# A graph network's second attention pass: the sum of weights as a product of its own, and SP's loads ahead of its store

## The chip, the cores and the metric

The kernel runs on one core of a Trainium2 chip. The metric is the device time of one execution in microseconds. The engines are named as in the profile: PE (matrix products; PEld is its loading of the stationary operand, which can overlap products), DVE, ACT, POOL, and SP, which here only issues DMAs.

## What is computed

Four graph layers follow each other over 6250 nodes with 256 features and 100000 edges sorted by destination, each with a residual sum and a layer norm. The second is a graph attention network of two attention layers; its second layer, with a single head of 64 features, is what the change touches:

```python
def _gat_layer(x, src, dst, W, a_src, a_dst, b, num_nodes):
    H, C = a_src.shape
    h = (x @ W).reshape(num_nodes, H, C)
    al_s = jnp.einsum('nhc,hc->nh', h, a_src)
    al_d = jnp.einsum('nhc,hc->nh', h, a_dst)
    logits = jax.nn.leaky_relu(al_s[src] + al_d[dst], 0.2)
    alpha = _segment_softmax(logits, dst, num_nodes)
    msg = h[src] * alpha[:, :, None]
    out = jax.ops.segment_sum(msg, dst, num_segments=num_nodes)
    return out.reshape(num_nodes, H * C) + b
...
h = jax.nn.relu(_gat_layer(x, src, dst, W1, att_src1, att_dst1, b1, num_nodes))
h = _gat_layer(h, src, dst, W2, att_src2, att_dst2, b2, num_nodes)
return h @ Wf + bf
```

The softmax over the edges of a node is a sum of `exp(...) * h[src]` divided by the sum of `exp(...)`. The kernel forms both sums over the edges and divides once per node.

## The kernel before

`attention_pass` (L1075) runs twice, once for each attention layer. Edges come in 784 tiles of 128. A loop takes 16 of them (`RING`), so there are 49 loops; the first three are written out (`WITHIN` is 2) and 46 run in a hardware loop. A loop has four batches of four tiles, and two halves of eight tiles, each half with a PSUM bank of its own.

For a tile, POOL gathers the 128 rows of the sources (L1127). DVE forms the exponents of a batch (L1302 to L1309), ACT takes the exponentials (L1178 into PSUM, L1182 for keeping), and DVE makes the tile's matrix of ones for the destinations (`onehots`, L1329) and multiplies the rows by their weights (L1334). PE then multiplies rows and `onehots` (L1258, in `multiply`): the rows are the stationary operand, the 128 columns of `onehots` stream. Each product of this kernel is in fp32 and shows as two records. After a half, DVE adds the bank to the sums of a window of nodes (`add`, L1343).

In the second layer (`inside` is true) the weight of a destination isn't laid out beforehand. SP loads a row of destinations to all partitions (`dst_row`, 512 KB, L1145) and the shares of a window of nodes (L1147); DVE compares (`from_window`, L1319, in `turned_onehots`), and PE brings the shares to the edges with eight products for a half (`shares`, L1239), each with a stationary operand of 128 columns and one streamed column.

The second layer has one head, and there `folded` is true: ACT writes the kept weights into column 64 of the gathered rows, and the product has 65 columns (`lanes`), the last of which adds up the weights. In the first layer, with four heads, `folded` is false: the weights lie in `edge_weight`, and a third product, of 4 columns, adds them up beside the two of 128 columns.

Finished blocks of 128 nodes are closed within the loops by `SecondAttentionBlock`, each step at a fixed place of an engine's program. PE: `pe_third` (L1037, L1038) of the earlier block after tile 2, `shares` after tile 3, `pe_first` (L851, L852) after tile 7, `shares` after tile 11, `pe_second` (L863) after tile 13. DVE: batch 0, `turned_onehots`, `add`, `dve_divide` (L939, L944), batches 1 and 2, `turned_onehots`, `dve_late` (L1065, L285 to L290), `dve_invert`, `add`, batch 3, `dve_later` (to L305). ACT: `act_own`, the exponentials with `act_left` (L900), `act_clear` (L890, L892) and the root (L277) among them, and copies of indices for POOL (L1186).

What follows is fixed by semaphores. POOL may gather into a tile's place when its product of the loop before is done. DVE's batches 2 and 3 read the shares of the second half. SP's load of half `n` waits until the shares that read the same buffer are done. SP's store of a normalised block waits for `normal_ready`, and DVE's `dve_late` of the next block waits for that store (`kept`).

```python
pe.wait_ge(s.exponent_ready, i * batches + (n - 1) * per_half)   # shares
sync.wait_ge(s.shared, i * 2 + (n - 1))                          # load_half
dve.wait_ge(s.kept, b * 16 + 16)                                 # dve_late
```

Of the kernel before, what the change touches and what calls it, by code (L numbers as in the profile page):

```python
# [261 lines left out]
class Normalised:  # L262
# [5 lines left out]
    def __init__(self, nc, g, sbuf):  # L268
        self.nc, self.g = nc, g
        self.stats, self.mean = sbuf("stats", [P, 6]), sbuf("mean", [P, 2])  # L270
        self.spread, self.root = sbuf("spread", [P, 1]), sbuf("root", [P, 1])
        self.inverse, self.square = sbuf("inverse", [P, 1]), sbuf("square", [P, 1])
        self.normal = sbuf("normal", [P, g.features])
# [517 lines left out]
class AttentionBlock:  # L791
# [5 lines left out]
    def __init__(self, nc, g, sbuf, psum, own, features, heads, feature_bias, rectify):  # L797
        self.nc, self.g, self.own, self.features, self.heads = nc, g, own, features, heads
        self.chunks = math.ceil(features / P)
        self.width = features // self.chunks  # L800
        self.feature_bias_dram, self.rectify = feature_bias, rectify
        self.own_rows, self.own_scaled = sbuf("own_rows", [P, features]), sbuf("own_scaled", [P, self.chunks * P])
        self.own_weight, self.feature_bias = sbuf("own_weight", [P, heads]), sbuf("feature_bias", [self.width, 2])
        self.sums, self.left = sbuf("sums", [self.width, self.chunks, P]), sbuf("left", [self.width, self.chunks, P])
        self.turned = psum("turned")
        self.spread, self.product = psum("spread"), psum("product")

        self.folded = heads == 1
        self.lanes = self.width + 1 if self.folded else self.width
        if not self.folded:  # L810

            self.weights = self.spread[:, self.chunks * P:(self.chunks + 1) * P]
            self.weight_sum = sbuf("weight_sum", [heads, P])
        self.inverse = sbuf("inverse", [self.width if self.folded else heads, P])
        self.selector = sbuf("selector", [self.lanes if self.folded else heads, self.chunks, self.width])
        self.turned_copy = sbuf("turned_copy", [self.lanes, self.chunks, P])
# [258 lines left out]
def attention_pass(nc, g, table, kind, inside, **fields):  # L1075
# [6 lines left out]
    with ExitStack() as stack:  # L1082
        sbuf, psum = tiles_of(stack, nc)
        ends = kind(nc, g, sbuf, psum, own=table, **fields)
        features, heads, chunks, width = ends.features, ends.heads, ends.chunks, ends.width
# [24 lines left out]
        with phase(nc, "index_ready", "issued", "landed", "onehot_ready", "summed", "added", "cleared", "scaled",  # L1110
# [6 lines left out]
            @block.gpsimd  # L1117
            def _(pool):
                with pool.Fori(0, loops) as i:
                    for k in range(RING):  # L1120
                        if k % HALF == 0:
                            pool.wait_ge(s.index_ready, i * 2 + (k // HALF + 1))
                        if k % BATCH == 0:

                            pool.wait_ge(s.summed, i * batches + (k // BATCH + 1))
                            pool.sem_inc(s.issued, 1)
                        nc.gpsimd.indirect_dma_start(  # L1127
                            rows[:, k, :], None, table,
                            bass.IndirectOffsetOnAxis(ap=index[:, k:k + 1], axis=0),
                        ).then_inc(gathered[k], 16)  # L1130

            @block.sync
            def _(sync):
                def load_half(i, n):

                    if not inside:
                        return
                    h = n % 2
                    base = sync.value_load(g.half_base[0:1, bass.ds(i * 2 + (n + 1), 1)], min_val=0,
                                           max_val=(g.blocks - 1) * P)  # L1140
                    if not (isinstance(i, int) and 2 * i + n < 2):

                        sync.wait_ge(s.from_window_ready, i * 2 + (n - 1))
                        sync.wait_ge(s.shared, i * 2 + (n - 1))
                    sync.dma_start(dst_row[:, h, :], g.dst_flat[0:1, bass.ds(i * (RING * P) + n * (HALF * P), HALF * P)]  # L1145
                                   .to_broadcast([P, HALF * P])).then_inc(row_loaded[h], 16)
                    sync.dma_start(window_share[:, h, :],  # L1147
                                   table[bass.ds(base, P), features + heads:features + 2 * heads],
                                   allow_slow_non_contiguous=True).then_inc(share_loaded[h], 16)

                for n in range(2):
                    load_half(0, n)
                ends.sync_begin(sync, s)
                for n in range(2, 4):
                    load_half(0, n)
                for i in range(WITHIN + 1):
                    if i == WITHIN:
                        ends.sync_own(sync, s, 0)
                    load_half(i, 4)
                    load_half(i, 5)  # L1160
                with sync.Fori(WITHIN + 1, loops - 1) as i:
                    ends.sync_own(sync, s, i - WITHIN)
                    load_half(i, 4)
                    ends.sync_store(sync, s, i - (WITHIN + 1))
                    load_half(i, 5)
                for b in range(loops - 1 - WITHIN, g.blocks):
                    if b < g.blocks - 1:
                        ends.sync_own(sync, s, b)
                    ends.sync_store(sync, s, b - 1)
                ends.sync_store(sync, s, g.blocks - 1)  # L1170
                ends.sync_end(sync, s)
# [117 lines left out]
            def _(dve):  # L1289
# [58 lines left out]
                def turn(i, b=None, late=None):  # L1348
                    _, base = nc.values_load_multi_w_load_instructions(
                        g.half_base[0:1, bass.ds(i * 2, 2)], engines=[mybir.EngineType.DVE], min_val=0,  # L1350
                        max_val=(g.blocks - 1) * P, skip_runtime_bounds_check_because="a destination, or clamped")
                    base = list(base)
                    batch_of(i, 0)
                    turned_onehots(i, 2)
                    add(1, base[0], i * batches + batches, i * 2 + 1)
                    if late is not None:
                        ends.dve_divide(dve, s, late)
                    batch_of(i, 1)
                    batch_of(i, 2)
                    turned_onehots(i, 3)  # L1360
                    if late is not None:
                        ends.dve_late(dve, s, late)
                    if b is not None:
                        ends.dve_invert(dve, s, b)

                        dve.wait_ge(s.cleared, b + 2)
                    add(0, base[1], i * batches + (batches + HALF // BATCH), i * 2 + 2)
                    batch_of(i, 3)
                    if late is not None:
                        ends.dve_later(dve, s, late)  # L1370
# [1692 lines left out]
```

## Time and profile before

| | us |
|---|---|
| median of 3 runs | 8287.77 (8281.36 to 8289.04) |
| the profiled execution's own time | 8285.0 |
| its span, from the first instruction to the last | 8282.4 |
| PE busy in the span | 6037.8 (73%) |
| POOL busy in the span | 5768.3 (70%) |

Busy time is counted per engine; a busy PE is not a PE at its peak. The granted clock is the share of TensorE's 2.4 GHz that it was given; in these rows it has two levels, 0.5 (1.2 GHz) and 1.0. The first attention pass lies at about 2070 to 3130 us of the span, the second at about 3130 to 4220 us.

### The profile page before, as it was taken

The numbers are of one execution on the slowest core, as the hardware profiler recorded it, in microseconds if no ns is written. First come the engines' busy times: TensorE is split into PE (matmuls) and PEld (weight loads), VectorE is DVE, ScalarE is ACT, GpSimd is POOL, SyncE is SP. The second block draws the span as 40 slices with busy tenths as digits, with TensorE's granted clock in tenths as the row PEclk, the third lists the DMA queues.
The fourth block names the chain that finished last, engine by engine and source line by source line (L and its number), as shares of the span: only waits on it lengthen the run. The fifth ranks groups of instructions, "written<-read, shape, count | busy, mean of one in ns | idle before, by whom it ended". The sixth has DMA issues, their size and how long they took to land. (4 is left out here: it accounts for less than half of the span.)

```text
span 8282.4 us, 131522 instructions
## 1 busy us (share of the span) xinstructions
PE 6037.8 (73%) x30082; PEld 4685.0 (57%) x30082; DVE 3532.1 (43%) x13640; ACT 1573.3 (19%) x5156; POOL 5768.3 (70%) x5577
## 2 busy tenths in 40 slices
PE   3777777672788886787756666677777777777877
PEld 2444444471555555666655555566666666656665
DVE  3444444352666655555543333222222222233333
ACT  2333333220122221222212222100000000000000
POOL 4788888502777766777757777577776777767776
PEclk9888888786999995555569899788787877877676
DMA  7777777532444433333323333333343343334433
GB/s 232 143 115 115 115 115 113 103 117 76 107 116 117 116 96 79 83 82 81 84 84 119 117 117 119 95 118 117 118 118 107 117 118 118 117 106 117 118 118 105
DMA packets 530538, 925.56 MB, mean 112 GB/s; under 512 B 134472, under 2 KB 362234, under 8 KB 527866
## 3 DMA queue, kind: packets, MB, share of 16 engines
q0 software_dynamic: 330704, 676.12, 35.0%
q1 hardware_dynamic: 199722, 248.23, 9.5%
q8 instruction: 35, 0.57, 0.0%
q14 instruction: 77, 0.63, 0.0%
HBM read 731.08 MB, written 192.85 MB: 112 GB/s over the span
## 5 line engine op out<-in xcount | busy, mean ns | idle before, releaser
L711 PE MATMUL bank<-onehots,rows 128*128 128x128 f32 x12544 | 2521.6, 348 | 918.8 <-DMA rows<-gcn_rows,index 578.8
L711 PEld LDWEIGHTS bank<-onehots,rows 128*128 128x128 f32 x12544 | 2067.8, 241 | 1365.4 <-DMA rows<-gcn_rows,index 734.3
L655 POOL DMA_INDIRECT rows<-gcn_rows,index x2352 | 2232.7, 949 | 813.5 <-issue 656.1
L1127 POOL DMA_INDIRECT rows<-gat_rows,index x1568 | 1510.2, 963 | 641.2 <-issue 401.4
L1450 POOL DMA_INDIRECT support<-rows,index x784 | 1215.1, 1550 | 281.1 <-DMA support<-rows,index 154.7
L1258 PE MATMUL bank<-onehots,rows 128*128 128x128 f32 (+1 forms) x4704 | 947.6, 339 | 325.1 <-DVE rows L1334 324.8
L1258 PEld LDWEIGHTS bank<-onehots,rows 128*128 128x128 f32 (+1 forms) x4704 | 721.0, 202 | 526.1 <-issue 334.1
L655 POOL DMA_INDIRECT rows<-norm,index x784 | 742.9, 948 | 296.7 <-issue 224.8
L742 DVE TENSOR_SCALAR onehots<-iota,half_offset,edge_values 128x128 f32<-128x128 f32 x3136 | 856.3, 359 | 168.2 <-issue 98.0
L752 DVE TENSOR_TENSOR acc<-acc,bank 128x256 f32 x396 | 165.4, 418 | 1360.0 <-PE bank L711 1360.0
L1543 PE MATMUL cross_bank<-same_source,onehots 128*128 128x128 f32 x1568 | 373.9, 326 | 422.5 <-DVE same_source L1599 422.5
L1543 PEld LDWEIGHTS cross_bank<-same_source,onehots 128*128 128x128 f32 x1568 | 342.4, 228 | 531.7 <-issue 302.7
L1534 PE MATMUL rows_bank<-x_window,cross 128*128 128x256 f32 x1568 | 610.3, 479 | 20.0 <-ACT cross L1518 19.8
L676 ACT COPY index<-source 128x8 int32 (+1 forms) x392 | 77.4, 197 | 2138.8 <-DMA rows<-gcn_rows,index 1710.9
L1597 DVE TENSOR_SCALAR onehots<-iota,half_offset 128x128 f32<-128x128 f32 x784 | 241.7, 308 | 364.4 <-PE counts_bank L1549 279.3
L1534 PEld LDWEIGHTS rows_bank<-x_window,cross 128*128 128x128 f32 x1568 | 264.3, 211 | 225.6 <-issue 191.0
L1509 ACT COPY rows<-rows_bank 128x256 f32<-128x256 f32 x784 | 292.1, 373 | 483.0 <-PE rows_bank L1534 294.1
L1329 DVE TENSOR_SCALAR onehots<-iota,half_offset 128x128 f32<-128x128 f32 x1568 | 363.1, 303 | 8.9
L1549 PE MATMUL counts_bank<-onehots,values 128*3 128x128 f32 x1568 | 340.5, 305 | 0.0
L1239 PEld LDWEIGHTS share_bank<-window_share,from_window 128*128 128x128 f32 x1584 | 310.4, 299 | 14.3 <-DVE from_window L1319 14.3
L1334 DVE TENSOR_TENSOR rows<-rows,weight_bank 128x1024 f32<-128x1024 f32 (+1 forms) x392 | 318.2, 812 | 0.0
L1996 POOL DMA_INDIRECT scratch<-a_dst,first_edge x50 | 48.7, 973 | 379.6 <-PEq L45 364.7
(279 smaller groups left out, 6360.1 us busy)
## 6 DMA issues: line engine op xcount, KB each, us to landing
dst_row<-in_dst_flat SPq DMA_DIRECT2D x100, 512.0 KB
source_row<-in_src_flat SPq DMA_DIRECT2D x99, 512.0 KB, 4.9
rows<-gcn_rows,index POOLq DMA_INDIRECT x2352, 2.8
support<-zeros POOLq DMA_DIRECT2D x16, 1632.0 KB, 31.9
support_rows<-support SPq DMA_DIRECT2D x40, 640.0 KB, 7.7
rows<-gat_rows,index POOLq DMA_INDIRECT x1568, 2.7
gcn_rows<-out SPq DMA_DIRECT2D x150, 128.0 KB, 1.9
own_rows<-gcn_rows SPq DMA_DIRECT2D x150, 128.0 KB
```

The costliest lines, as they stand in the source:

```text
L655: nc.gpsimd.indirect_dma_start(rows[:, k, :], None, table, bass.IndirectOffsetOnAxis(ap=index[:, k:k + 1], axis=0),).then_inc(gathered[k], 16)
L711: done = nc.tensor.matmul(by_chunk(banks[h])[:, c, :], rows[:, k, c * P:(c + 1) * P], onehots[:, k, :], start=first and c == 0, stop=final ...
L742: made = nc.vector.tensor_scalar(onehots[:, k, :], g.iota[:], g.half_offset[:, tile], weights[:, 0, tile], ALU.is_equal, ALU.mult)
L1127: nc.gpsimd.indirect_dma_start(rows[:, k, :], None, table, bass.IndirectOffsetOnAxis(ap=index[:, k:k + 1], axis=0),).then_inc(gathered[k], 16)
L1239: done = nc.tensor.matmul(share_banks[h][:, k, :], from_window[:, h, k, :], window_share[:, h, :], start=True, stop=True)
L1258: done = nc.tensor.matmul(to, left, onehots[:, k, :], start=first and c == 0, stop=final and c == chunks - 1)
L1329: made = nc.vector.tensor_scalar(onehots[:, k, :], g.iota[:], g.half_offset[:, bass.ds(i * RING + k, 1)], None, ALU.is_equal)
L1334: nc.vector.tensor_tensor(here, here, weight_bank[:, batch, :, :].unsqueeze(3) .to_broadcast([P, BATCH, heads, share]), ALU.mult).then_inc ...
L1450: nc.gpsimd.indirect_dma_start(support[k % COPIES], bass.IndirectOffsetOnAxis(ap=index[:, k // HALF, k % HALF:k % HALF + 1], axis=0), rows ...
L1534: nc.tensor.matmul(rows_bank[k % 2][:, 0:g.features], cross[:, k % BUFS, :], x_window[:, k // HALF, :], start=True, stop=True).then_inc(s. ...
L1543: nc.tensor.matmul(cross_bank[k % 2][:, 0:P], onehots[:, b, :], same_source[:, b, :], start=True, stop=True)
L1549: nc.tensor.matmul(counts_bank[k // HALF][0:3, 0:P], values[:, k // HALF, k % HALF, :], onehots[:, b, :], start=(k % HALF == 0), stop=(k % ...
```

## The change

For every attention layer `folded` becomes false. In the second layer the kept weights then go to `edge_weight`; each tile has a product of 64 columns and one of a single column (`z_sums`); DVE adds up the sums of weights by an instruction of its own (L1345); `pe_first` gets a product for the block's own weight (L848); the reciprocal moves from `dve_divide` to `dve_invert` (L928, L931), where it is of the sums of weights and no longer of what `pe_second` has spread; `pe_second` spreads the inverse. In the looped part of SP's program both halves' loads now stand ahead of the store.

```diff
-        self.folded = heads == 1
+        self.folded = False
         self.lanes = self.width + 1 if self.folded else self.width
         if not self.folded:
...
                 with sync.Fori(WITHIN + 1, loops - 1) as i:
                     ends.sync_own(sync, s, i - WITHIN)
                     load_half(i, 4)
+                    load_half(i, 5)
                     ends.sync_store(sync, s, i - (WITHIN + 1))
-                    load_half(i, 5)
```

PE in the looped part of the second pass, from the shares behind tile 3 to the first step, before; `share_bank` takes the shares and `bank` the sums of a half:

```order
L1239 MATMUL share_bank_16314<-window_share,from_window 128x1 x8
L1249 REGISTER_ALU
L1258 MATMUL bank_16315<-onehots,rows 65x128 x4
L851 MATMUL turned<-identity,own_scaled 128x128
L852 ISA
L852 MATMUL turned<-acc,identity 128x128
```

The same place now:

```order
L1239 MATMUL share_bank_16316<-window_share,from_window 128x1 x8
L1249 REGISTER_ALU
L1258 MATMUL bank_16317<-onehots,rows 64x128
L1258 MATMUL bank_16317<-onehots,edge_weight 1x128
L1258 MATMUL bank_16317<-onehots,rows 64x128
L1258 MATMUL bank_16317<-onehots,edge_weight 1x128
L1258 MATMUL bank_16317<-onehots,rows 64x128
L1258 MATMUL bank_16317<-onehots,edge_weight 1x128 x2
L1258 MATMUL bank_16317<-onehots,rows 64x128
L848 MATMUL spread<-identity,own_weight 1x128
```

Four products have become eight that alternate in shape; in the last tile of a half the weight comes first.

DVE between `dve_late` and batch 3 in the same loop, the change as a difference; `acc` in L928 and L1345 is the row of the sums of weights:

```order
 L290 TENSOR_SCALAR spread<-mean 128x1
+L928 ISA
+L928 TENSOR_TENSOR weight_sum<-acc,spread 1x128
+L931 RECIPROCAL inverse<-weight_sum 1x128
 L1339 REGISTER_ALU
 L1343 ISA
-L1343 TENSOR_TENSOR acc<-acc,bank_16315 65x128
```

The sum and the reciprocal now stand ahead of the `add` and so of batch 3.

SP at the end of its loop; the rows with a plus are the second half's load, `norm` is the store's target:

```order
+L1145 DMA dst_row<-in_dst_flat 128x1024
+L1147 ISA
+L1147 DMA window_share<-gat_rows 128x1
 L1022 REGISTER_ALU
 L1023 ISA
 L1023 DMA norm<-normal 128x256
```

The store has moved from ahead of that load to behind it.

## Rows read from the trace of the kernel before

**Rows 1.** the page's head: span, and granted TensorE clock in 40 slices, tenths
```profile
span 8282.4 us, 131522 instructions
PEclk9888888786999995555569899788787877877676
```

**Rows 2.** windows, stretch: length, busy PE, PEld, DVE, ACT, POOL, clock, DMA, GB/s
```profile
2400.00:2800.00 400.00, 351.05 (x2281) 238.91 (x2280) 267.52 (x940) 83.09 (x420) 302.51 (x321) 1.00 0.44 116
3400.00:3700.00 300.00, 236.37 (x1040) 202.70 (x1040) 174.06 (x770) 81.85 (x266) 220.47 (x225) 0.55 0.31 82
5400.00:6000.00 600.00, 459.94 (x2274) 377.48 (x2275) 166.34 (x570) 46.83 (x149) 454.33 (x479) 0.80 0.40 118
```

**Rows 3.** timeline of one loop: start us, us, engine, line [idle before <-releaser]
```profile
3604.64 0.36 SPq L1023 DMA_DIRECT2D norm<-normal  x1
3605.43 0.16 DVE L1302 TENSOR_TENSOR bound<-share_bank,top 128x4 f32<-128x4 f32 x1 [0.97 <-issue]
3607.53 1.51 PE L1258 MATMUL bank<-onehots,rows 128*65 128x128 f32 x6 [1.33 <-DVE rows L1334]
3610.05 1.21 PE L1037 MATMUL product<-factor,left 64*128 64x256 f32 x2 [1.00 <-ACT left L900]
3612.20 0.63 PE L1258 MATMUL bank<-onehots,rows 128*65 128x128 f32 x2
3612.62 3.41 PE L1239 MATMUL share_bank<-window_share,from_window 128*128 128x1 f32 x16
3616.17 0.16 DVE L1302 TENSOR_TENSOR bound<-share_bank,top 128x4 f32<-128x4 f32 x1 [4.78 <-PE share_bank L1239]
3616.27 0.34 SPq L1145 DMA_DIRECT2D dst_row<-in_dst_flat  x1
3620.28 0.75 DVE L1319 TENSOR_SCALAR from_window<-dst_row,window_lane 128x1024 f32<-128x1024 int32 x1 [2.16 <-DMA dst_row<-in_dst_flat]
3626.83 0.16 DVE L1302 TENSOR_TENSOR bound<-share_bank,top 128x4 f32<-128x4 f32 x1 [0.98 <-issue]
```

**Rows 4.** POOL's gathers, 3400 to 4000 us; SP's store, first and last start
```profile
L1127 POOL DMA_INDIRECT rows<-gat_rows,index x450 | 441.2, 980 | 159.6 <-issue 108.0 <-ACT index L1186 27.8 <-PE bank L1258 23.8
L1023 SPq FUSED_REGOPS  x45: 60/60/60, 3219.2 to 4159.9; - x45
```

**Rows 5.** timeline, first attention pass: PE's start, then weight loads (PEld)
```profile
2097.62 1.20 PE L1258 MATMUL bank<-onehots,rows 128*128 128x128 f32 x4 [26.06 <-DVE rows L1334]
...
2098.75 0.09 PEld L1258 LDWEIGHTS bank<-onehots,edge_weight 128*4 128x4 f32 x2 [0.22 <-issue]
2099.27 0.93 PEld L1258 LDWEIGHTS bank<-onehots,rows 128*128 128x128 f32 x4 [0.43 <-issue]
...
2500.73 0.09 PEld L1258 LDWEIGHTS bank<-onehots,edge_weight 128*4 128x4 f32 x2
2501.05 0.52 PEld L1258 LDWEIGHTS bank<-onehots,rows 128*128 128x128 f32 x4 [0.22 <-issue]
```

**Rows 6.** timeline, second attention pass, weight loads of the second step and after
```profile
3604.46 0.29 PEld L863 LDWEIGHTS spread<-turned_copy,selector 65*64 65x64 f32 x2 [0.33 <-issue]
3605.08 0.72 PEld L1258 LDWEIGHTS bank<-onehots,rows 128*65 128x65 f32 x4 [0.33 <-issue]
```

**Rows 7.** timeline, second attention pass: shares while the clock is full
```profile
3641.54 1.84 PE L1239 MATMUL share_bank<-window_share,from_window 128*128 128x1 f32 x16
```

**Rows 8.** windows of 1 us, columns as in rows 2
```profile
3613.00:3614.00 1.00, 1.00 (x7) 1.00 (x6) 0.00 (x0) 0.00 (x0) 0.85 (x1) 0.50 0.20 34
2101.50:2102.50 1.00, 1.00 (x7) 0.55 (x5) 1.00 (x4) 0.14 (x2) 0.00 (x0) 0.72 0.00 0
```

**Rows 9.** lines of the first attention pass: duration ns min/median/max, first and last start
```profile
L928 DVE TENSOR_TENSOR weight_sum<-x,spread x50: 269/276/276, 2144.9 to 3097.1; 4x128 f32<-4x128 f32 x50
L931 DVE RECIPROCAL inverse<-weight_sum x50: 940/941/942, 2145.2 to 3097.4; 4x128 f32<-4x128 f32 x50
```

**Rows 10.** the page's DMA issues: KB each, median us to landing
```profile
gcn_rows<-out SPq DMA_DIRECT2D x150, 128.0 KB, 1.9
```

## Prediction

> **What bounds the kernel now.** The page comes first: a span of 8282.4 us, and a row of granted TensorE clock that drops to 5 tenths for the slices from about 3100 to 4200 us [rows 1]. This is the second attention pass, the only place that the change touches. The windows come next: while the first attention pass has the clock at 1.00 and the later passes over edges have 0.80, the second attention pass has 0.55, that is nearly always the lower of the two levels (1.2 GHz), with PE busy for 79% of the time [rows 2].
>
> Then one loop of 16 tiles, in order of time [rows 3]. It closes on itself, and this chain sets its length: DVE starts batch 0 at 3605.43; its products start on PE at 3607.53; after three tiles PE runs the third step of an earlier block (`pe_third`, 3610.05 to 3612.20), the fourth tile, and eight share products (`shares`, two records each: 3612.62, 3.41 us). DVE has waited 4.78 us for them (3616.17), and SP loads the next row of destinations only then (3616.27). That lands for DVE's L1319 at 3620.28, behind it come `dve_late`, batch 3 and `dve_later`, and the next batch 0 starts at 3626.83: 21.40 us. The register steps of SP's store give the same period over the pass: 44 steps from 3219.2 to 4159.9 us, 21.38 us each [rows 4]. POOL is close behind: its 450 gathers of a 600 us stretch are 441.2 us busy and 159.6 us idle, of which 27.8 us is waiting for ACT's index [rows 4]. Without that wait a loop of 16 gathers would be (600.8 - 27.8) / 450 x 16 = 20.4 us. So the pass can gain at most 1.0 us a loop, whatever becomes of PE.
>
> **What the change adds on PE.** Each tile has had one product of 65 columns (two records of 0.213 us at the low clock, the rate of the dense shares in rows 3: 3.41 / 16). It now has one of 64 columns and one of a single column, each with 128 streamed columns. The first attention pass runs such a mix already (128 columns beside 4), and there weight loads of unlike shape don't overlap the products before them [rows 5]: at the low clock the pair of records of the narrow product holds PE from 2098.75 to 2099.27, 0.52 us where two dense records take 0.43, with the loader idle for 0.22 us ahead of it and 0.43 us behind. At the full clock it is 2500.73 to 2501.05, 0.32 us. For a 64-column pair between products of another shape the second pass has a row: the second step, 3604.46 to 3605.08, 0.62 us, loader idle 0.33 us before and after [rows 6].
> - One tile at the low clock: 0.62 + 0.52 = 1.14 us, against 0.43 now. Sixteen give 18.2 us; where a half ends the order is turned (weight first, then rows), two equal shapes meet at three places a loop, which saves some 0.1 to 0.2 us each: 17.9 us.
> - Shares, twice a loop: 6.8 us. Third step 2.15 us [rows 3], second step 0.62 us [rows 6]. First step: four records at 0.213 and the new `own_weight` product at the 0.52 us of rows 5: 1.4 us.
> - Sum of PE's work in a loop at the low clock: 17.9 + 6.8 + 2.15 + 0.62 + 1.4 = 28.9 us. Before, the same sum is 6.8 + 6.8 + 2.15 + 0.62 + 0.85 = 17.2 us.
> - At the full clock: a tile is 0.32 + about 0.36 us (an estimate: the 64-column pair lies between the 0.32 us of rows 5 and twice 0.213), so 16 give 10.8 us; shares at the full clock are 1.84 us for 16 records [rows 7], so 3.7; the rest is half of 4.2 us, 2.1. Sum 16.6 us.
>
> So PE becomes the bound unless the clock rises: with the full clock granted for a share h of the time, a loop takes 28.9 / (1 + 0.74 h), as 28.9 / 16.6 = 1.74. It equals the present 21.38 us at h = 0.48, a granted clock of 0.74. That is the point from which the sign turns.
>
> **What the clock will do.** Products back to back raise it: in the first pass it rose in the stretch 2101.5 to 2102.5 (0.72), some 4.4 us after products of this mix began at 2097.62 [rows 5, 8]. Shares, with one streamed column, don't: from 3612.62 to 3617 and on PE is never idle and the clock stays at 0.50 [rows 3, 8]. In the changed loop PE works through two runs of products, each ended by shares. Run B is batch 3, second step, batch 0, third step and the fourth tile: 8 x 1.14 - 0.2 + 0.62 + 2.15 = 11.7 us at the low clock. Run A is batch 1, first step and batch 2: 10.4 us. I take it that the clock rises 5.5 us into run B (4.4 us as in the row, and about one more for the less dense mix), that the other 6.2 us then take 6.2 / 1.74 = 3.6 us, that the shares behind it are fast (1.84 us) and take the clock down again: 10.4 + 3.4 + 5.5 + 3.6 + 1.84 = 24.7 us. If it rises in the middle of run A too, some 2 us more are saved. I take 24.0 us, a granted clock near 0.64, between the 0.55 that the pass has and the 0.80 of the later passes, whose loops have as many products of 128 streamed columns and no shares.
>
> A rule of the Trainium skill, "TensorE: Matmul & The Clock Gate", section "Why this matters for your kernels", speaks against this: a TensorE that is kept busy without a break gets its full clock, and a PE with more work would then run the loop at h near 1, at POOL's 20.4 us. The row of 3613 to 3614 goes against it: PE 1.00 busy, clock 0.50 [rows 8]. So the first rival below gets little of the chance.
>
> **The other parts.** DVE: the reciprocal of 0.94 us moves from `dve_divide` (64 x 128) to `dve_invert` (1 x 128), where the first pass shows 0.27 us for the sum and 0.94 us for the reciprocal; with the gap between them 1.3 us now stand between `dve_late` and batch 3, and the two sums of a single row after `add`, which I price like it at 0.27 us each [rows 9]. In the old chain all this would be some 1.5 us a loop, on the way from 3620.28 to 3626.83. With PE as the bound it is hidden: batch 3 would be ready some 11 us after the shares end, and PE gets to it only after run A and the other shares, 10.4 + 3.4 = 13.8 us after. ACT: as many instructions as before, its copies one lane shorter: nothing.
>
> SP: in the looped part the load of the second half (row and shares) now stands ahead of the store of `normal`. The load waits for shares of the next loop (3616.27), so the store, until now issued at 3604.64, goes some 12 us later, behind a 512 KB row. Queued behind the store in SP are the own rows of the next block and the next first half, both of which wait for later events; who waits for the store is `dve_late`, through `kept`. Another store of 128 KB lands 1.9 us after its issue [rows 10]. Landing side by side with the row, the store costs nothing; started only when the row has landed at 3620.28, it would hold `dve_late` from about 3621.0 to 3622.2. So the price lies between 0 and 1.2 us a loop; behind a PE-bound loop I take 0, by the same slack of 2.8 us (13.8 - 11), which covers the dearer end too; if PE were not the bound, it would be paid. The first attention pass is untouched: its loads are empty, and its products are as before. The loads, gathers and bytes stay the same.
>
> **Sum.** 46 looped turns x (24.0 - 21.38) = +120 us. The unrolled turns at either end, with PE waiting for DVE, I cost at 0 to 5 us. The profiled execution took 8285.0 us (span 8282.4 and 2.6 around it), 2.8 us below the median of the runs shown; that is no difference here. 8285 + 120 = 8405 us.
>
> **Rivals.**
> - Faster: unlike shapes of 64 and 1 columns overlap as like ones do, and the runs of products (then 6.8 us instead of 10 to 12, dense) lift the clock. For it: no row shows just these two shapes side by side, and the first pass holds 1.00 with narrow products. Against it: all pairs of unlike shapes that the trace has show the idle loader [rows 5, 6]. Then the chain of rows 3 loses about 3 us up to the shares (third step and shares at the full clock) and pays 1.5 on DVE and 0 to 1.2 for the store: 19.9 to 21.1 us, with POOL's 20.4 below which it can't go. Times 46 that is 45 to 13 us less; I take 8250. The "Step-by-step" section of the same page of the Trainium skill has loads pulled ahead of running matmuls, which is this rival; the 0.22 to 0.43 us of idle loader in rows 5 and 6 stand against it here.
> - Even: the clock comes to 0.72 to 0.76, near what the later passes have; PE's work and the old chain are then both near 21.4 us: 8285, within 20 us.
> - Slowest: the clock hardly rises, as in the pass now; 28.9 us a loop, 46 x 7.5 = +346 us: 8631. For it: the tile of 1.14 us has idle parts that the first pass's tile has fewer of.
> - The change doesn't do what it says: the looped part shows the store behind both loads, so it does; but that half of it could gain only if the load had waited for the store, and 3604.64 against 3616.27 shows that it hadn't. No gain is booked.
>
> **Chances.** Forecast (23 to 27 us a loop, 8360 to 8540) 0.70; slowest 0.10; even 0.09; faster 0.11. A measurement of this kernel tells about 0.2% (17 us) from no change; half of the even case I count within it, the rest slower: faster 0.11, same 0.05, slower 0.84. The range must reach from the even case to beyond the forecast and may leave out the fast end and the slowest: 8275 to 8560.
>
> **What would show it.** Right: L1258 in the second pass with 64-column and 1-column groups of 1568 records each, the loader idle before each change of shape; tiles 1.1 us apart at the low clock; PE over 90% busy in 3400 to 4000; POOL waiting for PE's products; L1319 no longer waiting for the row or not for long; a period of 23 to 27 us by L1023. Wrong: a clock over 0.74 in that stretch with a period of 21 us or less, or no idle loader between the two shapes. If the period is as forecast but DVE's L1065 waits for the store, the store and not PE is the cause.

## The result, and the profile after

The changed kernel takes 8406.7 us (median of 6 runs, 8395.57 to 8417.34), the kernel before 8284.47 (8281.36 to 8289.04): a ratio of 1.0147, 95% interval 1.0134 to 1.016. That is 122 us more. The profiled execution took 8402.53 us, with a span of 8397.0.

The windows, with the columns of [rows 2], are read first. Here is the second attention pass of the kernel before over 600 us:

```profile
3400.00:4000.00 600.00, 474.09 (x2082) 406.74 (x2082) 348.40 (x1540) 163.70 (x532) 440.71 (x450) 0.55 0.31 82
```

And these are the stretches of the changed kernel:

```profile
2400.00:2800.00 400.00, 350.74 (x2281) 238.87 (x2280) 267.37 (x940) 83.06 (x420) 302.63 (x320) 1.00 0.44 116
3400.00:4000.00 600.00, 590.37 (x2742) 313.04 (x2742) 328.52 (x1464) 146.24 (x478) 388.46 (x407) 0.68 0.28 74
5400.00:6000.00 600.00, 455.26 (x2267) 374.05 (x2267) 166.04 (x569) 46.19 (x147) 454.30 (x479) 0.81 0.40 117
```

The first attention pass and the later passes stand as in [rows 2]. In the second attention pass PE is busy for 590 of 600 us (98%), although the granted clock is higher than before, 0.68 against 0.55; every other engine gets through less in the same time, POOL 407 gathers instead of 450. PE is the bound now. The register steps of SP's store, the second line of [rows 4], give the period (line, count, least, median and longest ns, first and last start):

```profile
L1023 SPq FUSED_REGOPS  x45: 60/60/60, 3242.5 to 4288.7; - x45
```

(4288.7 - 3242.5) / 44 = 23.78 us a loop against 21.38, and 46 x 2.40 = 110 us of the 117.5 us that lie between the two profiled executions (8402.53 and 8285.0). When the same kernel ran once more, side by side with another one below, its period was (4301.8 - 3240.5) / 44 = 24.12 us, so periods of single executions differ by some 0.3 us.

The lines by form over 3400 to 4000 us (busy us, mean ns, idle time ahead and what ended it) show the products and POOL, which answers to rows 4:

```profile
L1127 POOL DMA_INDIRECT rows<-gat_rows,index x407 | 388.5, 954 | 211.7 <-issue 109.6 <-PE bank L1258 93.8 <-ACT index L1186 8.2
L1258 PE MATMUL bank<-onehots,rows 128*64 128x128 f32 x810 | 229.5, 383 | 9.6 <-DVE rows L1334 9.2
L1258 PE MATMUL bank<-onehots,edge_weight 128*1 128x128 f32 x812 | 196.7, 348 | 0.0
```

POOL's wait for PE has grown from 23.8 us to 93.8, its wait for ACT's index has shrunk from 27.8 to 8.2. The list of waits of the same stretch (total us, times, longest) says what PE's own time is lost to:

```profile
PEld bank L1258 <- issue: 202.3, 670, 0.7
DVE bound L1302 <- PE share_bank L1239: 149.9, 30, 7.6
...
DVE from_window L1319 <- DMA dst_row<-in_dst_flat: 70.3, 36, 2.6
...
PEld bank L1258 <- DVE onehots L1329: 11.0, 13, 2.3
...
PE bank L1258 <- DVE rows L1334: 9.2, 12, 2.2
```

For 202 us PE's loader stood still without a cause that the profile names (`issue`), 670 times, once for nearly each change of shape. The timeline of the loader shows the same at one place at the low clock and one at the full clock (start, length, and in brackets the idle time ahead):

```profile
3647.27 0.28 PEld L1258 LDWEIGHTS bank<-onehots,rows 128*64 128x64 f32 x2
3647.89 0.08 PEld L1258 LDWEIGHTS bank<-onehots,edge_weight 128*1 128x1 f32 x2 [0.33 <-issue]
3648.40 0.29 PEld L1258 LDWEIGHTS bank<-onehots,rows 128*64 128x64 f32 x2 [0.43 <-issue]
...
3652.58 0.19 PEld L1258 LDWEIGHTS bank<-onehots,rows 128*64 128x64 f32 x2
3652.94 0.08 PEld L1258 LDWEIGHTS bank<-onehots,edge_weight 128*1 128x1 f32 x2 [0.17 <-issue]
3653.25 0.19 PEld L1258 LDWEIGHTS bank<-onehots,rows 128*64 128x64 f32 x2 [0.22 <-issue]
```

A tile takes 3648.40 - 3647.27 = 1.13 us at the low clock and 3653.25 - 3652.58 = 0.67 us at the full one.

### The profile page after: what moved, and what is told of

It is laid out like the page before. It is cut to its first block and busy times, and to the rows that moved or that the text cites. A ratio compares the mean times of both kernels' runs of the same rounds, so it can differ in the third digit from the quotient of the medians.

```text
span 8397.0 us, 135253 instructions
## 1 busy us (share of the span) xinstructions
PE 6341.5 (76%) x31750; PEld 4574.6 (54%) x31750; DVE 3555.3 (42%) x13790; ACT 1572.8 (19%) x5156; POOL 5751.2 (68%) x5577
## 5 line engine op out<-in xcount | busy, mean ns | idle before, releaser
L1127 POOL DMA_INDIRECT rows<-gat_rows,index x1568 | 1491.5, 951 | 782.0 <-issue 424.8
L1258 PE MATMUL bank<-onehots,rows 128*128 128x128 f32 (+1 forms) x4704 | 997.2, 328 | 183.7 <-DVE rows L1334 182.9
L1258 PEld LDWEIGHTS bank<-onehots,rows 128*128 128x128 f32 (+1 forms) x4704 | 612.0, 187 | 555.9 <-issue 521.2
L1258 PE MATMUL bank<-onehots,edge_weight 128*4 128x128 f32 (+1 forms) x3136 | 665.9, 312 | 0.0
L1258 PEld LDWEIGHTS bank<-onehots,edge_weight 128*4 128x4 f32 (+1 forms) x3136 | 161.4, 85 | 282.5 <-issue 180.8
```

The lines of the kernel that those rows point to most:

```text
L1127: nc.gpsimd.indirect_dma_start(rows[:, k, :], None, table, bass.IndirectOffsetOnAxis(ap=index[:, k:k + 1], axis=0),).then_inc(gathered[k], 16)
L1258: done = nc.tensor.matmul(to, left, onehots[:, k, :], start=first and c == 0, stop=final and c == chunks - 1)
```

## The experiments

Ratios are to the kernel before on the same chip, with 95% intervals. Periods are read from SP's store as above.

**SP's order alone.**

```diff
                     load_half(i, 4)
-                    ends.sync_store(sync, s, i - (WITHIN + 1))
                     load_half(i, 5)
+                    ends.sync_store(sync, s, i - (WITHIN + 1))
```

> The kernel before with SP's reorder alone (both halves' loads ahead of the store), the 65-column product kept. Theory (PE's changes of shape are the whole loss): the store goes out some 12 us later, and dve_late waits for it 0 to 1.2 us in each of 46 loops, as PE isn't the bound here: 8284 to 8340 us, most likely within 20 us of the kernel before. Rival (the store is the loss): about 8400 us, with DVE's L1065 or L1319 waiting some 2.5 us more in a loop.

Measured 8300.52 against 8294.69 us, 1.0007 (0.9997 to 1.0016): no difference. The period is (4188.4 - 3235.3) / 44 = 21.66 us, 0.28 us a loop more, which is no more than two executions of the changed kernel differ by.

**The weights' product without SP's order.** The changed kernel with SP's store put back between the two loads; DVE's sums, the moved reciprocal and the product for the block's own weight stay in.

> The change without SP's reorder: the weights summed by a product of their own, the store still between the loads. Theory: as the changed kernel, 8395 to 8415 us, a loop of 23.8 us with PE busy over 95% of it. Rival (the store is part of the loss): 8350 to 8390 us.

Measured 8434.45 us, 1.0176 (1.0159 to 1.0193), with a period of 24.00 us: slower than the 8395 to 8415 us expected, and slower than the whole change, as if the loads ahead of the store gave something back. So both were run side by side.

> The changed kernel once more, beside the one without SP's reorder on the same chip. Theory (PE is the bound, the store costs nothing): 1.014 to 1.017 of the kernel before, and within 0.2% of the other. Rival (the loads ahead of the store gain something once PE is the bound): 0.2 to 0.4% below the other.

> The change without SP's reorder once more, beside the changed kernel on the same chip. Theory: within 0.2% of it. Rival: 0.2 to 0.4% above it, as e2_weights (1.0176 of before) was above the first timing of the changed kernel (1.0147).

The whole change: 1.0152 (1.0138 to 1.0166). Without SP's order: 1.0150 (1.0136 to 1.0164); the 1.0176 did not come again. The store's place makes no difference that can be measured, with PE as the bound or without. The loss belongs to the weights' product and what goes with it on DVE and PE, which the next runs take apart.

**As many products, but of one shape (before).** The kernel before issues its 65-column product a second time, into columns of the bank that nobody reads.

```diff
-                    if not folded:
+                    if folded:
+                        products.insert(0 if final else chunks,
+                                        (-1, banks[h][0:lanes, P:2 * P], rows[:, k, 0:lanes]))
+                    else:
```

> The kernel before with its 65-column product of the second pass issued twice for each tile, the second time into columns of the bank that nobody reads: twice the products, none of unlike shape. Theory (the changes of shape hold PE and keep it from filling its time): no idle loader between the twins, 24.1 us of PE's work in a loop at the low clock (64 x 0.213 + 6.8 + 2.15 + 0.62 + 0.85) and 12.3 at the full one, the runs of products dense, the clock well above 0.55, a loop of 20.4 to 21.4 us: 8240 to 8290 us. Rival (the mere number of products is the loss): PE at a clock like before, 22 to 24 us a loop, 8310 to 8410 us.

Measured 8256.69 us, 0.9957 (0.994 to 0.9973). Twice the products make the kernel faster than before. The windows of this run, and POOL's line:

```profile
3400.00:4000.00 600.00, 498.28 (x3144) 448.29 (x3144) 369.67 (x1626) 172.84 (x561) 455.42 (x471) 0.78 0.34 87
```

```profile
L1127 POOL DMA_INDIRECT rows<-gat_rows,index x471 | 456.8, 970 | 144.9 <-issue 137.0 <-PE bank L1261 4.6 <-ACT index L1186 3.4
```

The clock is 0.78 instead of 0.55, and the period 20.44 us. POOL waits for PE and ACT for 8.0 us in all: 600 / 471 x 16 = 20.4 us is its floor here.

**As many products, but of one shape (after).** The changed kernel with `edge_weight` 65 columns wide, zero but for column 0. Both products of a tile then have 65 columns; all else of the change stays, DVE's sums and SP's order too.

```diff
-            edge_weight = sbuf("edge_weight", [P, batches, BATCH, heads])
+            edge_weight = sbuf("edge_weight", [P, batches, BATCH, width + 1 if heads == 1 else heads])
...
+            return [(0, banks[h][0:width + 1, 0:P], rows[:, k, 0:width + 1])], (
+                banks[h][0:width + 1, P:2 * P], edge_weight[:, k // BATCH, k % BATCH, :])
```

> The changed kernel with everything that it adds (product of its own for the weights, DVE's sums, SP's order), but both products of the second pass 65 columns wide: the weights stand in column 0 of a 65-column tile of zeros, and the rows' product keeps its 65th column unread. As many products and streamed columns as in the changed kernel, and of one shape. Theory (the change of shape is what holds PE): no idle loader between the products, PE's work 24.1 us a loop at the low clock and 12.3 at the full one, the clock near the 0.78 of the run with twin products, 20.4 to 21.5 us a loop: 8245 to 8300 us. Rival (DVE's sum and reciprocal ahead of batch 3): 8330 to 8360 us. Rival (the number of products): 8390 to 8420 us.

Measured 8256.53 us, 0.9954 (0.9937 to 0.9971), with a period of 20.45 us. The windows, and the loader's lines by form:

```profile
3400.00:4000.00 600.00, 515.92 (x3157) 456.44 (x3155) 380.61 (x1698) 172.17 (x557) 456.94 (x470) 0.78 0.34 85
```

```profile
L1267 PEld LDWEIGHTS bank<-onehots,edge_weight 128*65 128x65 f32 x932 | 165.1, 190 | 0.0
L1267 PEld LDWEIGHTS bank<-onehots,rows 128*65 128x65 f32 x931 | 154.2, 187 | 101.5 <-DVE onehots L1338 84.7 <-issue 9.8
```

The loader's idle time without a named cause is 9.8 us, where the changed kernel had 202.3; what is left is waiting for DVE. Between this kernel and the changed one lies the width of the stationary operands, 65 and 65 against 64 and 1 (with one clearing of `edge_weight` at the start), and 8406.7 against 8256.5 us (ratios 1.0147 and 0.9954). The unlike shapes are the cause.

**Fewer changes of shape.** In each batch the four rows products stand together and the four weights products together.

```diff
+                        batch = range(k // BATCH * BATCH, k // BATCH * BATCH + BATCH)
+                        if last and k % BATCH == 0:
+                            for j in batch:
+                                one(j, True)
+                        done = one(k, False)
+                        if not last and k % BATCH == BATCH - 1:
+                            for j in batch:
+                                done = one(j, True)
```

> The changed kernel with the same products in another order: in each batch of the second pass the four products of rows stand together and the four of weights stand together (weights first in the second batch of a half), so 2 changes of shape in a batch instead of 7 or 8. Theory: PE's work in a loop falls from 28.9 to 25.8 us at the low clock and from 16.6 to about 11 at the full one, the runs are denser and raise the clock further, PE is no longer the bound: 20.5 to 22 us a loop, 8245 to 8315 us. Rival (number of products): as the changed kernel, 8395 to 8415 us. Rival (DVE's sum and reciprocal ahead of batch 3 are the loss): about 1.5 us a loop over the kernel before, near 8350 us.

Measured 8390.13 us, 1.012 (1.0103 to 1.0137): the expectation missed. Its windows, two of its waits, and its timeline around the shares:

```profile
3400.00:4000.00 600.00, 538.82 (x2764) 373.47 (x2763) 334.05 (x1498) 151.50 (x492) 395.12 (x412) 0.69 0.30 75
```

```profile
DVE bound L1320 <- PE share_bank L1239: 156.4, 25, 7.1
PEld bank L1259 <- issue: 54.2, 156, 0.7
```

```profile
3645.48 1.86 PE L1259 MATMUL bank<-onehots,edge_weight 128*1 128x128 f32 x8
3647.27 3.57 PE L1239 MATMUL share_bank<-window_share,from_window 128*128 128x1 f32 x16
3650.98 0.16 DVE L1320 TENSOR_TENSOR bound<-share_bank,top 128x4 f32<-128x4 f32 x1 [7.08 <-PE share_bank L1239]
```

The loader's idle time without a named cause falls from 202.3 us to 54.2, and PE works for 538.8 us instead of 590.4 in the stretch. Yet the period only falls to 23.43 us, hardly further than two executions of the changed kernel differ, and the interval touches that of the change itself. The reading put to the test next is that the old chain is the bound again, with more in it: four weights products now stand ahead of the shares, at the low clock, and DVE waits 7.08 us (4.78 in [rows 3]). For this the weights products of batches 0 and 2 went behind the shares.

```diff
-                        if not last and k % BATCH == BATCH - 1:
-                            for j in batch:
-                                done = one(j, True)
+                        if not last:
+                            return
...
                             shares(i, k // HALF + 1)
+                            if chunks == 1:
+                                for j in range(k - BATCH + 1, k + 1):
+                                    done = nc.tensor.matmul(z_sums(k // HALF), edge_weight[:, j // BATCH, j % BATCH, :],
```

> The grouped order of e4_grouped, with the weights' products of batches 0 and 2 behind the shares that follow these batches instead of ahead of them. In e4_grouped PE was idle for 10% of 3400 to 4000 us and DVE waited 7.1 us for the shares, that is longer than before the change. Theory (with few changes of shape PE is no longer the bound and the chain through the shares is): 8 records, 1.8 us at the low clock, leave the chain, 23.4 us a loop become 21.5 to 22.3: 8285 to 8335 us. Rival (PE is the bound in the grouped order too): within 15 us of it, near 8390.

Measured 8321.14 us, 1.004 (1.0024 to 1.0055), a period of 21.82 us. PE is as busy in the stretch as with the grouping alone (541.84 us, in the line below), but DVE waits less for the shares, and the rival of a PE-bound kernel near 8390 us is out.

```profile
3400.00:4000.00 600.00, 541.84 (x2940) 382.47 (x2940) 357.70 (x1592) 159.23 (x522) 425.85 (x440) 0.74 0.33 80
```

```profile
DVE bound L1324 <- PE share_bank L1239: 106.6, 22, 5.3
```

**The chain of before, from its DVE side.** First longer: the kernel before with the sum and the reciprocal of one row ahead of batch 3, and a one-row sum behind `add`, all without use.

```diff
+            self.nc.vector.tensor_tensor(self.spare[0][:], self.ones[:], self.ones[:], ALU.add
+                                         ).then_inc(s.weights_summed, 1)
+            dve.wait_ge(s.weights_summed, b + 2)
+            self.nc.vector.reciprocal(self.spare[1][:], self.spare[0][:]).then_inc(s.weights_kept_aside, 1)
```

> The kernel before with DVE's added work alone: in the second pass a sum and a reciprocal of one row ahead of batch 3's add, and a sum of one row behind each add; their results go to spare tiles that nobody reads. Theory (the loop before is a chain through DVE, PE, SP and back, and this lies on it): 0.27 + 0.94 + 0.1 + 0.2 = 1.5 us more in each of 46 loops, 22.9 us a loop, 8335 to 8375 us. Rival (DVE's work is hidden, as DVE is busy for 58% only): within 20 us of the kernel before.

Measured 8343.42 against 8291.85 us, 1.0061 (1.0044 to 1.0078). The period is (4208.0 - 3218.0) / 44 = 22.50 us: 1.12 us more, and 46 x 1.12 = 52 us is the whole difference. It is three quarters of the 1.5 us expected.

Then shorter: the kernel before without the reciprocal in `dve_divide`, so that the division is left out of what is computed.

```diff
-            self.nc.vector.reciprocal(self.inverse[:], self.spread[0:self.width, 0:P]).then_inc(s.weights_inverted, 1)
-            dve.wait_ge(s.weights_inverted, b + 2)
-            inverse = self.inverse[:].unsqueeze(1)
+            inverse = self.view(self.spread)
```

> The kernel before without the reciprocal in DVE's dve_divide (the sums are multiplied by the spread sum of weights, the division is left out). Theory (chain): pe_third waits 1.0 us for what follows this reciprocal, so 0.94 us of the chain go, and POOL's 20.4 us a loop is the floor: 20.4 to 20.7 us, 8240 to 8258 us. Rival (POOL or PE sets the loop before, not the chain): within 10 us of the kernel before.

Measured 8242.88 us, 0.9941 (0.9925 to 0.9958), at 20.42 us a loop, POOL's floor:

```profile
3400.00:4000.00 600.00, 499.48 (x2180) 429.61 (x2179) 343.90 (x1594) 174.22 (x564) 456.76 (x471) 0.54 0.35 87
```

**The chain of before, from its PE side.** The kernel before with the third step behind the shares instead of ahead of them.

```diff
-                        if late is not None and k == 2:
+                        if late is not None and k == (BATCH - 1 if inside else 2):
                             ends.pe_third(pe, s, late)
```

> The kernel before with PE's third step of the second pass behind the shares of tile 3 instead of behind tile 2; nothing else. Theory (chain): the third step, 2.15 us, and the 1.0 us for which it waits for ACT's left leave the chain ahead of the shares, which then end about 1.6 us or more earlier; POOL's 20.4 us a loop is the floor: 8240 to 8260 us. Rival (the third step's result is then late for dve_late): within 15 us of the kernel before, with DVE's L1065 waiting for PE's L1038.

Measured 8240.39 against 8287.96 us, 0.9944 (0.9929 to 0.9959), at 20.38 us a loop. Nothing is left out of what is computed, so this is a version that beats both kernels. Its windows:

```profile
3400.00:4000.00 600.00, 504.66 (x2173) 441.01 (x2171) 368.23 (x1618) 168.95 (x560) 456.75 (x471) 0.52 0.34 86
```

## Why the prediction was right, and where it was not

**The bound before: right, its floor partly by luck.** The closed chain of [rows 3] reacts to what is put on it or taken off it on DVE's side (22.50 and 20.42 us) and on PE's side (20.38). Each shortening stops at the 20.4 us worked out from POOL's gathers, and the two runs with twice the products of one shape stop there too. But the working took ACT's wait of 27.8 us off POOL's 600.8 and left PE's 23.8 in; without both it gives (600.8 - 27.8 - 23.8) / 450 x 16 = 19.5 us. At the floor both waits are nearly gone (8.0 us with the products twice), while POOL's idle time with no named cause grows from 108.0 / 450 = 0.24 us a gather to 137.0 / 471 = 0.29. The two nearly cancel.

**The tile: right.** 1.13 us against the forecast 1.14 at the low clock, 0.67 against 0.68 at the full one. The groups of 64 and 1 columns, the loader idle at each change of shape, PE over 90% busy, POOL waiting for PE and a period between 23 and 27 us are all there. Only the two runs with twice the products of one shape show that the shape is the cause, and not the number of products: the "faster" rival said that such products would lift the clock and give 8250 us, and with its condition made true the kernel took 8256.5. Under this rival stood the rule of the Trainium skill, "TensorE: Matmul & The Clock Gate", section "Step-by-step", that loads are pulled ahead of running matmuls. The trace agrees for neighbours of one shape (9.8 us of idle loader without a named cause) and not for 64 beside 1 column (202.3 us).

One reading under the tile was too wide: "all pairs of unlike shapes that the trace has show the idle loader". In the loop of [rows 3] the kernel before changes between 128 and 65 columns with no idle loader:

```profile
3612.41 3.54 PEld L1239 LDWEIGHTS share_bank<-window_share,from_window 128*128 128x128 f32 x16
3615.83 1.62 PEld L1258 LDWEIGHTS bank<-onehots,rows 128*65 128x65 f32 x8
3617.43 0.55 PEld L851 LDWEIGHTS turned<-identity,own_scaled 128*128 128x128 f32 x2
```

The forecast did not need this, since its pairs are 128 beside 4, 64 beside 65 and 64 beside 1, but what sorts the pairs was not tested.

**PE's work and the clock: two terms mis-sized that cancelled.** The sum of 28.9 us at the low clock was too small. Per loop PE was busy for 590.37 / 600 x 23.78 = 23.4 us; at a full-clock share of 0.36 that is 23.4 x (1 + 0.74 x 0.36) = 29.6 us of low-clock work. This timeline of PE has two of the places:

```profile
3640.33 1.22 PE L1037 MATMUL product<-factor,left 64*128 64x256 f32 x2
...
3642.63 0.69 PE L1258 MATMUL bank<-onehots,rows 128*64 128x128 f32 x2
...
3643.77 3.58 PE L1239 MATMUL share_bank<-window_share,from_window 128*128 128x1 f32 x16
3647.27 0.69 PE L1258 MATMUL bank<-onehots,rows 128*64 128x128 f32 x2
...
3651.44 0.38 PE L848 MATMUL spread<-identity,own_weight 128*1 128x128 f32 x2
...
3652.58 0.43 PE L1258 MATMUL bank<-onehots,rows 128*64 128x128 f32 x2
```

The third step took 2.30 us, not 2.15; the shares 3.50, not 3.41; the first step 1.14 us at the full clock. At the low clock, where 1.4 us were forecast, it takes 3906.78 - 3904.82 = 1.96 us in another loop:

```profile
3904.82 0.58 PE L848 MATMUL spread<-identity,own_weight 128*1 128x128 f32 x2
...
3906.78 0.69 PE L1258 MATMUL bank<-onehots,rows 128*64 128x128 f32 x2
```

Its four records were costed as dense ones, though now they too stand beside other shapes (L852's operand has 64 rows instead of 65). Against this the clock came to 0.68, not 0.64, a full-clock share of 0.36 for 0.28. With the forecast's work and the measured clock PE's part of a loop would be 28.9 / (1 + 0.74 x 0.36) = 22.8 us, with the measured work and the forecast's clock 29.6 / (1 + 0.74 x 0.28) = 24.5. It was 23.4, and 0.4 us for which PE was idle. That PE is the bound held; that 23.78 lies so near the forecast 24.0 is luck.

**Where the clock rises: wrong.** The step "the shares behind it are fast and take the clock down again", with the rise only in run B, does not hold in every loop. In the loop shown the tiles from 3651.07 on, in run A, are fast (0.43 us a pair for 0.69). Windows of the changed kernel, stretches of PE without a break:

```profile
3428.00:3430.30 2.30, 2.30 (x17) 2.29 (x17) 0.00 (x0) 0.00 (x0) 1.69 (x3) 0.74 0.14 26
3430.30:3436.00 5.70, 5.70 (x22) 2.27 (x21) 2.78 (x12) 0.30 (x2) 2.95 (x4) 0.50 0.50 145
3635.00:3651.00 16.00, 16.00 (x59) 8.35 (x58) 5.04 (x24) 1.09 (x6) 7.54 (x8) 0.50 0.21 61
3644.00:3647.00 3.00, 3.00 (x16) 3.00 (x16) 0.00 (x0) 0.00 (x0) 1.89 (x2) 0.50 0.06 11
3651.00:3655.26 4.26, 4.26 (x25) 1.98 (x24) 3.05 (x8) 2.43 (x5) 2.33 (x3) 1.00 0.13 33
3667.00:3669.00 2.00, 2.00 (x19) 1.90 (x17) 0.00 (x0) 0.00 (x0) 1.70 (x2) 1.00 0.15 34
```

The first, the fourth and the last are shares. At 3428 the clock falls within them and the products behind them are slow, as forecast; at 3644 it is 0.50 and stays there, at 3667 it is 1.00 and stays there. So shares went with a fall in some loops and not in others, and the clock rose in both runs. This costs the forecast little, since it took 24.0 as a value between, but its working from 5.5 us into run B is not what happened.

The Trainium skill's rule, same page, section "Why this matters for your kernels", that a TensorE kept busy gets its full clock, would have made the loop 20.4 us. In 3400 to 4000 us PE was busy for 98% and the granted clock was 0.68, and from 3635 to 3651 it was 0.50 with PE busy for 16.00 us of 16.00: the trace does not agree with it for this mix.

**DVE's slack of 2.8 us: wrong.** "13.8 against 11 us" priced run A at the low clock throughout. In the loop shown run A and the second shares took PE from 3647.27 to 3657.2, 9.9 us, while batch 3's rows were ready only at 3657.37:

```profile
3655.26 1.95 PE L1239 MATMUL share_bank<-window_share,from_window 128*128 128x1 f32 x16
...
3657.52 0.40 PE L1258 MATMUL bank<-onehots,rows 128*64 128x128 f32 x2 [0.31 <-DVE rows L1334]
```

```profile
3656.96 0.41 DVE L1334 TENSOR_TENSOR rows<-rows,weight_bank 128x256 f32<-128x256 f32 x1
```

In about half of the 25 loops of the stretch (13 waits of the loader, 12 of PE) PE came first and waited. So the old chain and PE's work are nearly equally long in the changed kernel. That is also why grouping, which took a tenth of PE's busy time a loop away, gave no gain clear of the noise (1.012 against 1.0147), and why the step to 21.82 us came only when the weights products went behind the shares. For the same reason the sign "L1319 no longer waiting for the row or not for long" failed: 70.3 us in 36 waits, where the kernel before has

```profile
DVE from_window L1319 <- DMA dst_row<-in_dst_flat: 58.8, 28, 2.3
```

The row is asked for when the shares that used its buffer are done, in both kernels.

**DVE's and SP's terms.** The DVE work, 1.5 us a loop if on the chain, measures 1.12. SP's store was taken at 0 of 0 to 1.2 us, and is 0, but not by the slack that the forecast named for it: alone in the kernel before, where the chain has no slack, it costs nothing that can be measured either. That fits the end of the bounds at which the store lands beside the row.

**The sum.** The looped part brought 46 x 2.40 = 110 us where 120 were forecast. The unrolled turns were costed at 0 to 5 us and cost about 14. The first and last start of L1258, in the kernel before and in the changed one, give the length of both attention passes:

```profile
L1258 PE MATMUL bank<-onehots,rows x4704: 272/275/583, 2097.6 to 4182.6; 128*128 128x128 f32 x131, 128*65 128x128 f32 x65
L1258 PE MATMUL bank<-onehots,rows x4704: 272/276/583, 2093.3 to 4302.6; 128*128 128x128 f32 x131, 128*64 128x128 f32 x65
```

They grew from 2085.0 to 2209.3 us, by 124.3, and the first of them is unchanged. What the rest of the two executions differs by, 117.5 - 124.3 = -7 us, brought the sum nearer to the forecast, which is luck again.

## What to carry to other kernels

Count PE's cost by neighbours: a product of one column beside one of 64 cost more here than a second product of 65 columns, because in these traces the loader doesn't work ahead across that change of shape. Where a small product must be added, try padding its stationary operand to its neighbour's width, or keep it in spare columns of the product that is there, as the kernel before does. And before an engine's work is cut, ask which of its instructions the other engines wait for: in the kernel before, moving one step of 2.15 us behind the shares gave 0.56%, while taking a tenth off PE's work in the changed kernel gave no gain clear of the noise.

## What was not expected

More work on PE made the kernel faster: with every product of a tile issued twice, the clock rose from 0.55 to 0.78 and the time fell by 0.43%. The list of waits shows where it went, before and with the products twice: DVE waits less for the shares.

```profile
DVE bound L1302 <- PE share_bank L1239: 134.2, 28, 4.8
DVE bound L1305 <- PE share_bank L1239: 57.6, 16, 5.5
```

The clock doesn't follow the busy share of PE in these runs: 84% busy went with 0.52 (third step moved), 83% with 0.78 (products twice), 90% with 0.69 (grouped) and 98% with 0.68 (the change). What sets it within a loop was not settled.
